# A 64-column comparison per unit moved from VectorE to GpSimd, and fewer normalisation batches, in a two-layer graph kernel

## Chip, cores and metric

The kernel runs on one core of one Trainium2 chip. The metric is the device time of one execution in microseconds (us). Engines are named TensorE (PE in the profile), VectorE (DVE), ScalarE (ACT), GpSimd (POOL) and SyncE (SP, here only a queue that issues DMAs).

## The reference

`x` holds 100000 nodes of 128 features; there are 50000 edges `(src, dst, type)`, sorted by `dst`. Cut to what matters:

```python
h = relu(layernorm(x))                                   # first layer
c = concat(h[src], h[dst], relation[type]) @ W1 + b1
b = leaky_relu(c @ w2)
alpha = softmax of b over the edges of one dst
x = x + leaky_relu(segment_sum(c * alpha, dst))

h = relu(layernorm(x))                                   # second layer
agg = segment_sum(h[src], dst)
x = x + where(node has an edge, agg, h)
```

## The kernel before

Both layers work on units of consecutive nodes, one after the other, as a software pipeline: each engine has its own instruction list, written out in the order of a step counter `s`, and semaphores tie the lists together.

**First layer.** A unit is 384 nodes (`NODES`); there are `NU` = 261. For each unit GpSimd gathers the rows of the edges' sources (two indirect DMAs of 128 rows, L1112) into one of 16 slots (`XE`). VectorE takes mean and variance of all rows (`stats`, L1223), ScalarE normalises them (`norm`, L1527 and L1530), TensorE turns, multiplies and sums.

**Second layer.** A unit is 8 groups of 128 nodes (`UG`); there are `NU2` = 98. GpSimd gathers the edges' source rows from the result of the first layer (`gather2`, L1122): five indirect DMAs of 128 rows for an even unit, four for an odd one, three for the last, into one of 8 slots (`XE2`); before it fills a slot it waits until TensorE is done with the unit that had it (`L2.y`). VectorE makes the 0/1 matrices that say which gathered row belongs to which node (`select2`, L1344): five comparisons per unit with 14 blocks of 128 columns in all, the last of them 128x256. It also takes the statistics (`stats2`) and adds TensorE's sums to the nodes (`add2`, L1458). ScalarE normalises (`norm2`, L1544 and L1549). TensorE multiplies the identity with the nodes' own rows (L1645) and each block of the 0/1 matrices with the gathered rows (L1655).

**Batches.** The step from variances to scale factors is made for several units at once: VectorE makes `var` (L1231), ScalarE a logarithm and an exponential (`roots`, L1513 and L1515), VectorE four or five small instructions (`ln_piece`, L1242 to L1257). `LNB` and `LNB2` list the batches' sizes. A batch of units `lo` to `hi` must have all its statistics at step `lo - 4` (`statistics_steps`), so a larger batch reads its last units earlier. In a step of the second layer VectorE's order is: `ln_piece` 0, `add2(s-1)`, `ln_piece` 1, `select2(s+2)`, the other pieces, `stats2`, `variances`.

GpSimd's list in the second layer is only this:

```python
for u in range(NU2):
    gather2(u)
```

`selT` is a buffer of the first layer (16 blocks of 128 columns per partition) that the second layer does not use. `row2` holds the column numbers 0 to 511 in each partition, `plc2` the place of each edge.

Of the kernel before, what the change touches and what calls it, by code (L numbers as in the profile page):

```python
# [4 lines left out]
P = 128  # L5
D = 128
# [450 lines left out]
LB = 8  # L457
SB_ = 8
# [6 lines left out]
UT = 5  # L465
LB2 = 3
XE2 = 8
XS2 = 14
FIRST = (4, 2)
ROUNDS = -(-PT // 2)  # L470
UPPER = 64
# [17 lines left out]
def gnn_two_layers(nc, x, src_e, dst_e, typ_e, rel, w1, b1, w2, out):  # L489
    f32, bf16, i32, u32 = mybir.dt.float32, mybir.dt.bfloat16, mybir.dt.int32, mybir.dt.uint32  # L490
    ALU, ACT, AX = mybir.AluOpType, mybir.ActivationFunctionType, mybir.AxisListType.X
# [16 lines left out]
    NU2 = -(-GROUPS // UG)  # L508
    NP2 = NU2 // 2
# [15 lines left out]
    with ctx:  # L525
# [6 lines left out]
        def sem(name):  # L532
            return ctx.enter_context(nc.semaphore(name))
# [17 lines left out]
        plc2 = sb("plc2", [P, PT * NP2], f32)  # L551
# [23 lines left out]
        row2 = th[:, 0, 0:4 * P]  # L575
        selT = sb("selT", [P, 4, UE, 2, P], f32)
# [42 lines left out]
        k_rows2, k_rows2T, k_tables2, k_flag2, k_row2 = sem("k_rows2"), sem("k_rows2T"), sem("k_tables2"), sem("k_flag2"), sem("k_row2")  # L619
        x_in = Ring(sem, "x_in", XS2, 32)  # L620
        gathered = Ring(sem, "gathered", XE, 16 * UE)
# [267 lines left out]
        with nc.If(flag == 0), ExitStack() as ctx2:  # L889
# [15 lines left out]
                    self.x1 = sem(f"x1_{n}")  # L905

            L1, L2 = Layer(1), Layer(2)
            turns, s_own = sem("turns"), sem("own")
            stored = Ring(sem, "stored", XS2, 32)
            tables_in = Ring(sem, "tables_in", TB, 32)  # L910
# [4 lines left out]
            def cut(sizes, most, total=NU):  # L915
                at, found = 0, []
                while at < total:
                    n = min(sizes[len(found)] if len(found) < len(sizes) else most, total - at)
                    found.append((at, at + n))
                    at += n  # L920
                return found
# [1 line left out]
            def by_unit(batches):  # L923
                return {u: j for j, (lo, hi) in enumerate(batches) for u in range(lo, hi)}

            LNB, SMB = cut((2, 2, 4, 4, 4, 4) + 29 * (LB,) + (4, 2, 2, 1), LB), cut((), SB_)
            LN_OF, SM_OF = by_unit(LNB), by_unit(SMB)
            LNB2 = cut((1, 1, 2) + 28 * (LB2,) + 2 * (2,) + 6 * (1,), LB2, NU2)
            LN2_OF = by_unit(LNB2)
            SM_END = {hi - 1: k for k, (lo, hi) in enumerate(SMB)}  # L930
            PAIRS = -(-NU // 2)
# [35 lines left out]
            def xs2_of(u):  # L967
                at = QU * UN + UG * (u % XS2)
                return xgroups[:, at:at + UG, :]
# [5 lines left out]
            def groups2(u):  # L975
                return UG if u < NU2 - 1 else UG - 2
# [4 lines left out]
            def spans2(u):  # L981

                first = u % 2 * UG
                found = []
                for k in range(u % 2 * (UT - 1), u % 2 * (UT - 1) + UT - (u == NU2 - 1)):
                    lo, hi = max(SPANS[k][0], first), min(SPANS[k][0] + SPANS[k][1], first + UG)
                    found.append((k, lo - first, hi - lo, lo - SPANS[k][0]))
                return found
# [11 lines left out]
            def _(sp):  # L1000
# [7 lines left out]
                def load_x2(q):  # L1008
# [6 lines left out]
                    else:  # L1015
                        sp.wait_ge(stored.of(NQ + q - XS2), stored.count(NQ + q - XS2))
                    for rows_, g0, g1, np_ in parts2_of(x1_d, q):
# [80 lines left out]
                for n in range(NQ + NU2 - XS2, NQ + NU2):  # L1098
                    sp.wait_ge(stored.of(n), stored.count(n))

            @block.gpsimd
            def _(pool):
                last_row = nc.gpsimd.to_reg(N - 1)

                def gather(u):
                    wait(pool, L1.nrm, u - XE + 1)
                    pool.sem_inc(turns, 1)
                    for e in range(UE):
                        if u < FIRST[e]:
                            continue  # L1110
                        j = column(u, e)
                        nc.gpsimd.indirect_dma_start(out=xe_of(u)[:, e, :], out_offset=None, in_=x,  # L1112
                                                     in_offset=bass.IndirectOffsetOnAxis(ap=idx_t[:, j:j + 1], axis=0),
                                                     bounds_check=last_row, oob_is_err=False
                                                     ).then_inc(gathered.of(u), 16)

                def gather2(u):
                    wait(pool, L2.y, u - XE2 + 1)
                    pool.sem_inc(turns, 1)
                    for k in range(tiles2(u)):  # L1120
                        j = NP2 * (u % 2 * UT + k) + u // 2
                        nc.gpsimd.indirect_dma_start(out=xe2_of(u)[:, k, :], out_offset=None, in_=x1_d,  # L1122
                                                     in_offset=bass.IndirectOffsetOnAxis(ap=idx2[:, j:j + 1], axis=0),
                                                     bounds_check=last_row, oob_is_err=False
                                                     ).then_inc(gathered.sems[u % XE2], 16)

                def window2(k):
                    if k == 0:
                        pool.wait_ge(k_borders, 2)
                    else:  # L1130
                        pool.wait_ge(k_rows2, k)
                    nc.gpsimd.indirect_dma_start(out=win2.rearrange("p c t -> p (c t)"), out_offset=None, in_=tab_d,
                                                 in_offset=bass.IndirectOffsetOnAxis(ap=at2[:, k:k + 1].bitcast(u32), axis=0)
                                                 ).then_inc(k_win2, 16)

                for u in range(NU):
                    if (u - T_WINDOW) % T_APART == 0 and 0 <= (u - T_WINDOW) // T_APART < ROUNDS:
                        window2((u - T_WINDOW) // T_APART)
                    gather(u)
                pool.wait_ge(s_c, NU)  # L1140
                nc.gpsimd.iota(row2, pattern=[[1, 4 * P]], base=0, channel_multiplier=0, allow_small_or_imprecise_dtypes=True
                               ).then_inc(k_row2, 1)
                for n in range(NQ - XS, NQ):
                    pool.wait_ge(stored.of(n), stored.count(n))
                pool.wait_ge(L1.nrm, NU)
                pool.wait_ge(k_tables2, ROUNDS)
                for u in range(NU2):
                    gather2(u)

            spare = cs[:, :, :, :].rearrange("p a b c -> p (a b c)")  # L1150
            WIDE = max(sum(n for k, g, n, c in spans2(u)) for u in (0, 1)) * P
# [6 lines left out]
            def sel2_of(u):  # L1158
                return sel2[:, u % 3, :] if u % 3 < 2 else sel2_third
# [4 lines left out]
            def _(dve):  # L1164
                v = nc.vector
# [171 lines left out]
                def select2(u):  # L1337
                    if not valid2(u):
                        return
                    wait(dve, L2.y, u - 2)  # L1340
                    at, to = 0, sel2_of(u)
                    for k, first, n, c in spans2(u):
                        j, n = NP2 * k + u // 2, n * P
                        last = v.tensor_scalar(to[:, at:at + n], row2[:, c * P:c * P + n], plc2[:, j:j + 1], None, ALU.is_equal)  # L1344
                        at += n
                    last.then_inc(L2.sel, 1)

# [244 lines left out]
            def _(pe):  # L1592
                mm, tr = nc.tensor.matmul, nc.tensor.transpose
# [46 lines left out]
                def aggregate2(u):  # L1640
                    pe.wait_ge(L2.nrm, u + 1)
                    y, half = sums2[u % 3], UG // 2
                    for b in range(2):
                        n = min(half, groups2(u) - b * half)
                        mm(y[:, b, 0:n * D], ident[:, :], own2_[:, u % 3, b * half:b * half + n, :].rearrange("p g d -> p (g d)"),  # L1645
                           start=True, stop=False, skip_group_check=True)
                    at = 0
                    pe.wait_ge(L2.sel, u + 1)
                    spans = spans2(u)
                    ends = {g: i for i, (k, first, n, c) in enumerate(spans) for g in range(first, first + n)}  # L1650
                    for i, (k, first, n, c) in enumerate(spans):
                        rows_ = shared2[:, u // 2 % 2, :] if k == UT - 1 else edge2[:, u % 3, k % UT, :]
                        for g in range(first, first + n):
                            if g < groups2(u):
                                last = mm(y[:, g // half, g % half * D:(g % half + 1) * D], sel2_of(u)[:, at:at + P], rows_,  # L1655
                                          start=False, stop=ends[g] == i, skip_group_check=True)
                            at += P
                    last.then_inc(L2.y, 1)
# [24 lines left out]
                for s in range(L1.first_step, NU + LAG + 1):  # L1683
# [9 lines left out]
                    k, at = divmod(s - T_WINDOW, T_APART)  # L1693
# [63 lines left out]
```

## Time and profile before

| | before |
|---|---|
| three runs | 1655.18, 1658.07, 1658.39 us |
| median | 1658.07 us |
| profiled execution: time / span | 1655.18 / 1651.0 us |
| busy share PE, DVE, ACT, POOL | 89%, 90%, 81%, 70% |
| first layer's steps | about 50 to 1034 us |
| second layer | about 1034 to 1651 us |

The profile is of one execution. Busy time of an engine is the time in which it executes; the gaps between instructions are listed with what ended them, and "issue" is a gap in which the engine waited for nothing that the profile shows.

### The profile page before, as it was taken

Reading aid. Unit: us, or ns where it says so; the run is one execution under the profiler, and the core shown is the slowest. Engines: PE = TensorE matmul, PEld = TensorE weight load, DVE = VectorE, ACT = ScalarE, POOL = GpSimd, SP = SyncE. Lnnn points to the kernel's source line nnn. Section 1 sums busy time; section 2 is a strip of 40 time slices with the busy share of each in tenths; the row PEclk is TensorE's granted clock in tenths of the full one; section 3 lists DMA queues with packets and bytes.
Section 4 is the critical chain, followed back from the end, with each engine's and each line's share of the span. In section 5 each row is a group of like instructions: output and inputs, shape, how many; then the busy total and the mean of one; then the engine's idle time right before and its main releaser. Section 6 shows DMA issues by size and latency. Waiting matters only on the chain.

```text
span 1651.0 us, 35081 instructions
## 1 busy us (share of the span) xinstructions
PE 1468.0 (89%) x12139; PEld 1322.9 (80%) x12139; DVE 1483.2 (90%) x4126; ACT 1337.9 (81%) x3500; POOL 1163.8 (70%) x994
## 2 busy tenths in 40 slices
PE   1599999999999999999999996378889888789897
PEld 0489999999999999999999996256667667667675
DVE  6679999999999999999999989488889888889996
ACT  0589898898989898898889883378888887888896
POOL 5678877777767878878787600777777777777771
PEclk9999999999999999999999999699999999989999
DMA  3565666666666666666666555377888888788863
GB/s 98 163 177 137 187 185 182 179 164 177 169 174 182 185 177 165 176 176 181 187 178 179 152 163 154 81 193 208 219 219 230 216 222 225 210 220 228 227 186 108
DMA packets 469368, 298.80 MB, mean 181 GB/s; under 512 B 35662, under 2 KB 438084, under 8 KB 469190
## 3 DMA queue, kind: packets, MB, share of 16 engines
q1 hardware_dynamic: 433942, 243.28, 53.4%
q0 software_dynamic: 35248, 53.28, 12.8%
q8 instruction: 95, 1.56, 0.4%
q14 instruction: 83, 0.68, 0.1%
HBM read 203.78 MB, written 104.34 MB: 187 GB/s over the span
## 4 chain that ended last, share of the span: by engine, by line
PE 55%; DVE 14%; POOL 10%; issue 6%; ACT 6%; DMA 5%; SPq 1%; DVEq 0%; POOLq 0%
POOL xe L1122 7%; PE c_p L1618 7%; PE t_p L1604 6%; PE c_p L1619 6%; PE c_p L1621 5%; DVE st L1223 4%; POOL xn L1122 3%; PE t_p L1601 3%; PE t_p L1606 3%; PE y_p L1634 3%; PE t_p L1605 3%; PE y_p L1636 3%; ACT cs L1544 3%; PE y_p L1635 3%; PE y_p L1637 3%
## 5 line engine op out<-in xcount | busy, mean ns | idle before, releaser
L1112 POOL DMA_INDIRECT xe<-in_x,idx_t x516 | 678.8, 1316 | 208.4 <-issue 150.1
L1122 POOL DMA_INDIRECT xe<-x_d,idx x332 | 337.7, 1017 | 133.9 <-issue 128.7
L1527 ACT ACTIVATE an<-xn,nbias,rstd 128x128 f32<-128x128 f32 x783 | 326.6, 482 | 3.1 <-DVE nbias L1257 3.1
L1223 DVE BATCH_NORM_STATS2 st<-xn 128x6 f32<-128x256 f32 x843 | 310.1, 413 | 13.6 <-DMA xn<-x_d,idx 8.6
L1544 ACT ACTIVATE cs<-xn,nbias,rstd 128x128 f32<-128x128 f32 x782 | 310.2, 479 | 0.0
L1530 ACT ACTIVATE ae<-xe,nbias,rstd 128x128 f32<-128x128 f32 x522 | 226.2, 482 | 0.0
L1223 DVE BATCH_NORM_STATS2 st<-xe 128x6 f32<-128x256 f32 x446 | 174.3, 411 | 49.0 <-DMA xe<-x_d,idx 48.9
L1618 PE MATMUL c_p<-w1a,th 128*128 128x129 f32 x1044 | 216.0, 289 | 0.0
L1619 PE MATMUL c_p<-w1b,th 128*128 128x129 f32 x1044 | 202.6, 276 | 0.0
L1333 DVE TENSOR_SCALAR sel<-row,plc_t,alpha 128x256 f32<-128x256 bf16 x522 | 194.4, 413 | 3.4
L1562 ACT ACTIVATE cs<-c_p 128x258 f32<-128x258 f32 x261 | 100.3, 384 | 95.1 <-PE c_p L1623 92.5
L1621 PE MATMUL c_p<-relk,ot 128*128 128x129 bf16 x1566 | 176.8, 221 | 0.0
L1645 PE MATMUL y_p<-cs,ident 128*128 128x512 f32 x132 | 83.5, 765 | 97.3 <-ACT cs L1549 57.0
L1604 PE MATMUL t_p<-selT,an 128*128 128x256 f32 x522 | 159.0, 387 | 5.6 <-DVE selT L1310 5.6
L1619 PEld LDWEIGHTS c_p<-w1b,th 128*128 128x128 f32 x1044 | 159.4, 193 | 0.0
L1618 PEld LDWEIGHTS c_p<-w1a,th 128*128 128x128 f32 x1044 | 158.8, 192 | 0.0
L1556 ACT ACTIVATE th<-t_p 128x512 f32<-128x512 f32 x261 | 150.6, 577 | 3.6 <-PE t_p L1606 3.5
L1568 ACT ACTIVATE lr<-y_p 128x390 f32<-128x390 f32 x261 | 125.3, 480 | 20.2 <-PE y_p L1637 20.2
L1621 PEld LDWEIGHTS c_p<-relk,ot 128*128 128x128 bf16 x1566 | 133.5, 99 | 6.8
L1122 POOL DMA_INDIRECT xn<-x_d,idx x108 | 110.0, 1019 | 32.9 <-issue 30.2
L1645 PEld LDWEIGHTS y_p<-cs,ident 128*128 128x128 f32 x132 | 27.4, 231 | 123.8 <-ACT cs L1549 59.9
L1450 DVE TENSOR_TENSOR xn<-xn,lr 128x768 f32<-128x768 f32 x131 | 124.2, 948 | 0.0
(207 smaller groups left out, 3698.1 us busy)
## 6 DMA issues: line engine op xcount, KB each, us to landing
xn<-in_x SPq DMA_DIRECT2D x130, 384.0 KB, 6.1
x_d<-xn SPq DMA_DIRECT2D x130, 384.0 KB, 7.6
xn<-x_d SPq DMA_DIRECT2D x194, 256.0 KB, 4.5
out<-xn SPq DMA_DIRECT2D x194, 256.0 KB, 3.2
plr<-place_d SPq DMA_DIRECT2D x65, 256.0 KB, 3.7
tyr<-types_d SPq DMA_DIRECT2D x65, 256.0 KB, 5.5
xe<-in_x,idx_t POOLq DMA_INDIRECT x522, 3.5
xe<-x_d,idx POOLq DMA_INDIRECT x332
```

Source lines behind the costliest of these rows:

```text
L1112: nc.gpsimd.indirect_dma_start(out=xe_of(u)[:, e, :], out_offset=None, in_=x, in_offset=bass.IndirectOffsetOnAxis(ap=idx_t[:, j:j + 1], ax ...
L1122: nc.gpsimd.indirect_dma_start(out=xe2_of(u)[:, k, :], out_offset=None, in_=x1_d, in_offset=bass.IndirectOffsetOnAxis(ap=idx2[:, j:j + 1], ...
L1223: return v.bn_stats(st[:, j % 2, c:c + 2, :].rearrange("p c t -> p (c t)"), rows_.rearrange("p r d -> p d r"))
L1333: last = v.tensor_scalar(sel[:, u % 4, e, :], row[:, :], plc_t[:, j:j + 1], alpha[:, k % 2, UE * at + e:UE * at + e + 1], ALU.is_equal, AL ...
L1527: a(an[:, u % 2, i, :], xs_of(u)[:, i, :], ACT.Relu, bias=nbias[:, j % 2, c:c + 1], scale=rstd[:, j % 2, c:c + 1])
L1530: last = a(ae[:, u % 2, e, :], xe_of(u)[:, e, :], ACT.Relu, bias=nbias[:, j % 2, c:c + 1], scale=rstd[:, j % 2, c:c + 1])
L1544: a(own2_[:, u % 3, g, :], xs2_of(u)[:, g, :], ACT.Relu, bias=nbias[:, j % 2, c:c + 1], scale=rstd[:, j % 2, c:c + 1])
L1556: a(th[:, u % 2, :], t_p[:, u % 2, :], ACT.Copy).then_inc(s_ev, 1)
L1604: mm(to[:, SLOTS:2 * SLOTS], an[:, u % 2, 1, :], one[:, P:3 * P], start=True, stop=False, skip_group_check=True)
L1618: mm(to, th[:, u % 2, e * P:(e + 1) * P], w1a[:, :], start=True, stop=False)
L1619: mm(to, th[:, u % 2, SLOTS + e * P:SLOTS + (e + 1) * P], w1b[:, :], start=False, stop=False)
L1621: mm(to, ot[:, u // QU % 2, 0, edges], relk[:, part_, :], start=False, stop=False)
```

## The change

For every unit of the second layer but the last, the last of the 14 blocks of the 0/1 matrix is no longer made by VectorE as part of a 128x256 comparison. VectorE makes columns 0 to 63 of it (`HERE`) in an instruction of its own, GpSimd columns 64 to 127 in an instruction behind the unit's gathers, both into a new ring of 8 blocks, `last2`, that lies in `selT`. TensorE waits for GpSimd's half (`s_last2`) ahead of the multiplication with this block. GpSimd waits once for `row2`. The batches of the first layer go from (2, 2, 4, 4, 4, 4), 29 of 8 and (4, 2, 2, 1) to (2, 2, 4, 4), 30 of 8 and (4, 2, 2, 1). Those of the second layer go from (1, 1, 2), 28 of 3, two of 2 and six of 1 to (1, 1, 2), 30 of 3 and (2, 1, 1).

```diff
+HERE = 64
...
+            s_last2 = sem("last2")
...
-            LNB, SMB = cut((2, 2, 4, 4, 4, 4) + 29 * (LB,) + (4, 2, 2, 1), LB), cut((), SB_)
+            LNB, SMB = cut((2, 2, 4, 4) + 30 * (LB,) + (4, 2, 2, 1), LB), cut((), SB_)
...
-            LNB2 = cut((1, 1, 2) + 28 * (LB2,) + 2 * (2,) + 6 * (1,), LB2, NU2)
+            LNB2 = cut((1, 1, 2) + 30 * (LB2,) + (2, 1, 1), LB2, NU2)
...
+            last2 = selT[:, :, :, :, :].rearrange("p u e h s -> p (u e h) s")[:, 0:XE2, :]
...
+                def select_last2(u):
+                    if u == NU2 - 1:
+                        return
+                    k, first, n, c = spans2(u)[-1]
+                    j = NP2 * k + u // 2
+                    nc.gpsimd.tensor_scalar(last2[:, u % XE2, HERE:P], row2[:, (c + n - 1) * P + HERE:(c + n) * P], plc2[:, j:j + 1], None, ALU.is_equal
+                                            ).then_inc(s_last2, 1)
...
+                pool.wait_ge(k_row2, 1)
                 for u in range(NU2):
                     gather2(u)
+                    select_last2(u)
...
-                    for k, first, n, c in spans2(u):
+                    for i, (k, first, n, c) in enumerate(spans2(u)):
+                        if i == UT - 1:
+                            n -= 1
                         j, n = NP2 * k + u // 2, n * P
                         last = v.tensor_scalar(to[:, at:at + n], row2[:, c * P:c * P + n], plc2[:, j:j + 1], None, ALU.is_equal)
+                        if i == UT - 1:
+                            last = v.tensor_scalar(last2[:, u % XE2, 0:HERE], row2[:, c * P + n:c * P + n + HERE], plc2[:, j:j + 1], None,
+                                                   ALU.is_equal)
                         at += n
...
                         for g in range(first, first + n):
+                            one = sel2_of(u)[:, at:at + P]
+                            if i == UT - 1 and g == first + n - 1:
+                                pe.wait_ge(s_last2, u + 1)
+                                one = last2[:, u % XE2, :]
                             if g < groups2(u):
-                                last = mm(y[:, g // half, g % half * D:(g % half + 1) * D], sel2_of(u)[:, at:at + P], rows_,
+                                last = mm(y[:, g // half, g % half * D:(g % half + 1) * D], one, rows_,
                                           start=False, stop=ends[g] == i, skip_group_check=True)
```

## Rows read from the trace of the kernel before

**Rows 1.** Busy us (x instructions) of PE, PEld, DVE, ACT, POOL by stretch; clock, DMA.
```profile
200.00:400.00 200.00, 199.74 (x1909) 194.11 (x1907) 195.09 (x528) 179.76 (x467) 153.65 (x112) 1.00 0.64 174
...
1400.00:1600.00 200.00, 176.78 (x1090) 138.69 (x1088) 178.83 (x490) 170.70 (x454) 153.94 (x152) 0.95 0.80 217
```

**Rows 2.** Waits of GpSimd, 1034.5 to 1616.1: us in total, times, longest.
```profile
POOL xe L1122 <- issue: 128.7, 315, 33.0
POOL xn L1122 <- issue: 30.2, 99, 0.3
POOL xe L1122 <- PE t_p L1655: 1.8, 6, 0.3
...
POOL xn L1122 <- PE c_p L1655: 0.6, 2, 0.3
```

**Rows 3.** GpSimd's groups in the second layer: busy us, mean ns, idle before.
```profile
L1122 POOL DMA_INDIRECT xe<-x_d,idx x332 | 337.7, 1017 | 133.9 <-issue 128.7 <-PE t_p L1655 1.8 <-PE c_p L1655 1.8
L1122 POOL DMA_INDIRECT xn<-x_d,idx x108 | 110.0, 1019 | 32.9 <-issue 30.2 <-PE y_p L1655 1.2 <-PE t_p L1655 0.9
```

**Rows 4.** Timeline of GpSimd (start, duration), first and last gather and some between.
```profile
1001.03 0.56 POOL L1141 IOTA th<- 128x512 f32 x1 [58.02 <-PE c_p L1623]
...
1034.58 1.00 POOL L1122 DMA_INDIRECT xe<-x_d,idx  x1 [32.98 <-issue]
...
1302.94 1.61 POOL L1122 DMA_INDIRECT xe<-x_d,idx  x1 [0.30 <-issue]
...
1563.51 1.00 POOL L1122 DMA_INDIRECT xe<-x_d,idx  x1 [0.30 <-issue]
...
1604.49 1.00 POOL L1122 DMA_INDIRECT xn<-x_d,idx  x1 [0.30 <-issue]
...
1615.09 1.00 POOL L1122 DMA_INDIRECT xe<-x_d,idx  x1 [0.30 <-issue]
```

**Rows 5.** Waits of other engines in the same stretch.
```profile
PE y_p L1645 <- ACT cs L1549: 55.7, 14, 6.9
DVE st L1223 <- DMA xe<-x_d,idx: 48.9, 21, 8.7
```

**Rows 6.** The chain that ended last, 1034 to 1616, shares by line.
```profile
by line: POOL xe L1122 19.5%; issue 14.5%; POOL xn L1122 9.1%; ACT cs L1544 7.7%; DMA xe<-x_d,idx 7.6%; DVE st L1223 6.9%; PE y_p L1655 5.8%; PE y_p L1645 4.6%; ACT cs L1549 4.0%; PE c_p L1655 3.9%; DVE cs L1344 2.8%; PE c_p L1645 2.3%; PE 
```

**Rows 7.** Timeline of the start: GpSimd's arithmetic, a cast and the gather it releases.
```profile
1.33 0.29 POOL L721 TENSOR_SCALAR_AFFINE_SELECT ident<-ident 128x128 f32<-128x128 f32 x1 [0.17 <-POOL ident L720]
...
2.73 0.14 POOL L729 MEMSET small<- 128x67 f32 x1
...
26.12 0.15 DVE L841 CAST xn<-xn 87x1 int32<-87x1 f32 x1
...
26.57 1.26 POOL L743 DMA_INDIRECT xn<-tab_d,xn  x1 [2.72 <-DVE xn L841]
```

**Rows 8.** VectorE's groups by shape, 1040 to 1651: the select.
```profile
L1344 DVE TENSOR_SCALAR cs<-th,plc 128x256 f32<-128x256 f32 x127 | 45.1, 355 | 0.0
...
L1344 DVE TENSOR_SCALAR cs<-th,plc 128x512 f32<-128x512 f32 x64 | 31.7, 495 | 0.0
```

**Rows 9.** Timeline of VectorE: one select of five pieces, merged.
```profile
1302.77 1.67 DVE L1344 TENSOR_SCALAR cs<-th,plc 128x256 f32<-128x256 f32 x5
```

**Rows 10.** Timelines of three engines at the first layer's start.
```profile
92.95 1.00 POOL L1112 DMA_INDIRECT xe<-in_x,idx_t  x1 [0.30 <-issue]
...
94.43 0.20 DVE L1231 TENSOR_SCALAR var<-st 128x42 f32<-128x42 f32 x1
...
96.24 0.23 ACT L1513 ACTIVATE lnv<-var 128x42 f32<-128x42 f32 x1
```

**Rows 11.** Timeline of VectorE at the end of the second layer.
```profile
1567.41 1.09 DVE L1223 BATCH_NORM_STATS2 st<-xe 128x6 f32<-128x256 f32 x3 [0.18 <-DMA xe<-x_d,idx]
...
1612.14 0.20 DVE L1242 TENSOR_TENSOR tiny<-var,rstd 128x42 f32<-128x42 f32 x1 [0.58 <-ACT rstd L1515]
...
1629.77 0.75 DVE L1223 BATCH_NORM_STATS2 st<-xe 128x6 f32<-128x256 f32 x2
```

## Prediction

> **What bounds the kernel now.** I read the table of busy time by stretches first [rows 1]. It shows two regimes. In the first layer TensorE is busy 199.7 of 200 us, so there only TensorE's work counts. In the second layer no engine looks full: TensorE 88%, VectorE 89%, ScalarE 85%, GpSimd 77%. Four engines near each other and none at the top is the picture in which one must ask what the idle time of each is.
>
> For GpSimd the answer is in the list of its waits [rows 2] and in its groups [rows 3]. It issues 440 indirect gathers of 1.02 us each. The idle ahead of them is nearly all "issue", 0.30 us each (the one of 33.0 us is the start of the layer). The waits for TensorE, which frees the gathers' slots, are 26 in six entries, of which the first and the last stand there, with 7.9 us in all (the idle less the issue in [rows 3]), and none is longer than the same 0.3 us. The timeline of the engine [rows 4] says it once more: the first gather starts at 1034.58 and the last at 1615.09, which is 439 intervals in 580.5 us, 1.322 us each, against 1.30 for one gather of 1.00 and its gap of 0.30. So GpSimd never stops: a unit of the second layer has 4.5 gathers, 4.5 x 1.32 = 5.9 us, and that is the layer's pace. The "77%" is an artefact of gaps not counted as busy. The waits of the others agree with it: VectorE waits 48.9 us for gathered rows, and TensorE for ScalarE, which is behind VectorE [rows 5]. The chain that ended last, read over this stretch, runs through these gathers for 28%, and through their gaps for 14% [rows 6]; no other engine's line has as much.
>
> **The change part by part.**
>
> *The added GpSimd instruction.* For 97 of the 98 units GpSimd now makes a 128x64 comparison behind the gathers of the unit. It waits for nothing, but it stands in the queue in which the next unit's gathers stand. Everything said above applies to it: what it occupies is added to the pace. Its price is not in the trace, since GpSimd does no arithmetic in the second layer. Nearest rows [rows 7]: a memset of 128x67 takes 0.14 us, and only writes; a select that reads and writes 128x128 takes 0.29. A piece of 64 columns that reads and writes lies between; I take 0.22, nearer the reading one, because it also fetches a scalar per partition. 97 x 0.22 = 21.3 us. The lower bound is nothing: the 0.30 us gap is also seen when a gather is released by a semaphore (VectorE's cast ends at 26.27, the gather starts at 26.57), so it is a start-up of the gather, and a short instruction might run inside it. The upper bound is 0.29 and a gap more that the alternation makes, 0.59 or 57 us. That the alternation costs code loading is unlikely: the first gather after the only other GpSimd instruction nearby, the iota, took 1.00 like all others [rows 4].
>
> The Trainium skill, GPSIMD Engine Reference, sections "Performance pitfalls for Q7 kernels" and "Specifications", gives 1.03 to 2.03 cycles per element for a compare at 1.2 GHz; from this I estimate 0.05 to 0.11 us for 64 columns, with a dispatch on top. By it the term would be 5 to 11 us and 97 dispatches, below my 21.3; no row here shows a comparison on GpSimd.
>
> *The VectorE side.* Of the select of a unit, one 128x256 piece becomes 128x128, and one of 128x64 is added. So VectorE does 64 columns less, but one instruction more. Pieces of 512 and 256 columns take 0.50 and 0.36 us [rows 8], so 64 columns are 0.04 us or a little less; five in a row take 1.67 us [rows 9] for 1792 columns, which at the slope of 0.55 ns a column leaves about 0.14 for each instruction. Net +0.1 us a unit, 10 us of VectorE in all. It is covered by VectorE's idle 0.6 us a unit (11% of 5.9) [rows 1]. With that cover gone it would be those 10 us. It takes no load off the engine either: the change is not a relief for VectorE in any unit.
>
> *The new wait of TensorE.* It waits for the comparison ahead of the last block of a unit. GpSimd issues that right behind the unit's gathers, and the normalised rows that TensorE needs anyway come from these gathers, via their landing, the statistics, the roots and ScalarE. For the last unit that is from 1616 to 1641 us [rows 4, 11]. The wait is always satisfied: nothing. No queue behind it is held.
>
> *Batches of the second layer.* 39 become 36, all among the last 13 units. A batch costs VectorE five or six small instructions (five starts of about 0.2) and a wait of 0.57 for the roots, about 1.7 us; three are 5 us. Do they come back at the end? Follow the last unit. The statistics of unit 97 stay at step 93, in a batch of one. What follows it, from its last statistics at 1630.5 to the end at 1651, has the same instructions in the same order: nothing. Ahead of it the batch of 94 and 95 must now have the rows of unit 95 at step 89, where unit 95 was read at step 91. Its last gather starts at 1604.49 [rows 4]; it lands 2.9 us after it ends (for unit 88: issue ended 1564.5, read at 1567.41 [rows 11]), at 1608.4. Four steps follow to step 93, two with a batch (about 7 us) and two with neither batch nor statistics (3.1 us), 5.3 on average as TensorE's 4.9 a unit also asks, so unit 97 is done at 1609.4 + 21 = 1630.5. That is when it was done before. What the fewer batches save is spent on reading two steps earlier: nothing, with -5 as the bound.
>
> *Batches of the first layer.* Two batches of 4 (units 12 to 19) become one of 8, that must be ready when the first of the two was: its variances started at 94.43, and ScalarE took them up at 96.24 [rows 10]. Now unit 19 must be in. Its second gather ends at 93.95 and lands 3 to 4 us later, at 97 to 98, so the variances are at 98 to 99, and ScalarE, which is without a pause there, waits 2 to 3 us, with TensorE behind it. One batch less gives ScalarE 0.47 back. Net +2 us, bounds 0 and +3. The later first layer has no slack to take it back, TensorE being full [rows 1].
>
> **Sum.** The profiled execution took 1655.18 us: + 21.3 (GpSimd) + 0 (VectorE, TensorE, the end) + 2 = 1678.5. It is the fastest of the three runs; their median is 2.9 above it. On the median: 1681.
>
> **The rivals.**
>
> *Port collisions.* VectorE's select and GpSimd's instruction disturb one another. For it: a gather that began 0.17 us after a select took 1.61 instead of 1.00 [rows 4, 9]. Against it: the mean gather is 1.02, though selects run for 1.67 of each 5.9 us. A comparison that reads and writes all the time may be hit harder: if it starts within a select (28%) and waits half of it (0.83), it is 0.23 a unit more, 22 us: 1703. If it waits only for the piece then running (0.2 on average), it is 5 us, and the forecast stands. The Trainium skill, SBUF - State Buffer, section "Two separate sides", says that GpSimd and a VectorE instruction that uses both ports lock each other out for a whole instruction; the stretched gather fits that, and no row tells whether the lock is let go between pieces.
>
> *Hidden in the gap.* The comparison runs in the 0.30 us ahead of the next gather. Then the pace stays at 5.9, and only the first layer's +0 to +2 remains: 1659. For it: unit boundaries, with a semaphore increment and a wait, have the same 0.30 as gaps within a unit. Against it: gathers and arithmetic share the engine, and the gap follows the end of one instruction.
>
> *Faster, by the fewer batches.* If the comparison is hidden, and the end is paced by VectorE and its batches rather than by the last gathers (unit 97 is read at 1629.77 [rows 11], 10.8 us after it landed), three batches less give up to 5 us: 1653. It decides once the comparison costs less than 0.03 us a unit. Without that it is swallowed.
>
> *GpSimd is not the sole limit.* The slots of the gathers come from TensorE, and its waits are just short of visible. If the ring of 8 units has a length of its own, some of the added time is absorbed: +8, 1666. Against it: 26 waits of 0.3 us [rows 2], which is the ordinary gap, in 98 units, so mostly the slot was free.
>
> **How the numbers follow.** Forecast (1672 to 1694) 0.50; collisions or a second gap (1694 to 1715) 0.20; partly absorbed 0.10; hidden 0.12; faster 0.08. The range leaves out the far ends of both sides: 1654 to 1706. 0.2% is 3.3 us, about what a measurement can tell here. Slower: 0.50 + 0.20 + 0.10 - 0.01 = 0.79; same: 0.12 and that 0.01 = 0.13; faster 0.08.
>
> **What the profile after would show.** GpSimd: 97 comparisons of 0.2 us, and a first-to-last gather distance of 580.5 + 21 = 602 us; if hidden, 581. VectorE's waits for gathered rows grow from 48.9 to about 60 or 70. The select in six pieces takes 1.77. TensorE's last block shows no wait for GpSimd. A pause of ScalarE of 2 to 3 us at 96. The distance from the last gather's start to the end stays at 36 us. The prediction is wrong if that first distance does not grow, or if it grows by more than 35.

## Result and the profile after

The changed kernel takes 1709.34 us (median of 5, 1706.94 to 1710.43) against 1658.07 us before; the ratio is 1.0315 with a 95% interval of 1.0303 to 1.0326. It is 51 us slower. Slower was forecast, but with 23 us, and the time lies 3 us above the range.

The table of stretches (us busy of PE, PEld, DVE, ACT, POOL) for the same two stretches as in [rows 1]:

```profile
200.00:400.00 200.00, 199.74 (x1912) 194.27 (x1911) 194.78 (x529) 179.57 (x467) 155.74 (x113) 1.00 0.64 176
...
1400.00:1600.00 200.00, 163.75 (x982) 126.25 (x981) 164.59 (x471) 151.10 (x399) 162.97 (x169) 0.92 0.74 200
```

The first layer is as it was. In the second all engines but GpSimd got idler: TensorE from 177 to 164 us, VectorE from 179 to 165, ScalarE from 171 to 151, while GpSimd rose from 154 to 163. That is what a slower pacemaker looks like. GpSimd's groups in the second layer, the answer to [rows 3]:

```profile
L1126 POOL DMA_INDIRECT xe<-x_d,idx x332 | 345.2, 1040 | 121.8 <-issue 118.2 <-PE c_p L1678 0.9 <-PE t_p L1678 0.6
L1126 POOL DMA_INDIRECT xn<-x_d,idx x108 | 112.6, 1043 | 28.2 <-issue 26.9 <-PE c_p L1678 0.6 <-PE t_p L1678 0.5
L1136 POOL TENSOR_SCALAR selT<-th,plc 128x64 f32<-128x64 f32 x97 | 60.0, 619 | 3.6
```

The new group takes 60.0 us, 0.619 us for each comparison, where I had put 0.22. The idle less the issue, which is GpSimd's wait for TensorE, fell from 7.9 to 4.9 us in these groups of gathers, so the slots came in time. The waits, the answer to [rows 2] and [rows 5] (us in total, times, longest):

```profile
POOL xe L1126 <- issue: 118.2, 295, 34.4
DVE st L1237 <- DMA xe<-x_d,idx: 77.1, 35, 9.2
```

VectorE's wait for gathered rows grew from 48.9 to 77.1. None of TensorE's waits in this profile is for GpSimd. The chain that ended last, 1040 to 1680 us, as in [rows 6]:

```profile
by line: POOL xe L1126 33.4%; issue 16.8%; POOL xn L1126 10.7%; POOL selT L1136 5.9%; ACT cs L1563 4.8%; PE y_p L1678 4.8%; PE y_p L1664 4.7%; DMA xe<-x_d,idx 4.4%; PE c_p L1678 3.4%; ACT cs L1568 2.6%; DMA xn<-x_d,idx 2.1%; PE c_p L1664 1.
```

Gathers had 29% of it and have 44%, the comparisons 6%. The timeline of GpSimd, the answer to [rows 4]: the first gather, the first comparison with its neighbours, the last gather.

```profile
1039.98 1.01 POOL L1126 DMA_INDIRECT xe<-x_d,idx  x1 [34.44 <-issue]
...
1045.22 1.00 POOL L1126 DMA_INDIRECT xe<-x_d,idx  x1 [0.30 <-issue]
1046.27 0.47 POOL L1136 TENSOR_SCALAR selT<-th,plc 128x64 f32<-128x64 f32 x1
1046.91 1.09 POOL L1126 DMA_INDIRECT xe<-x_d,idx  x1 [0.17 <-issue]
...
1675.71 1.01 POOL L1126 DMA_INDIRECT xe<-x_d,idx  x1 [0.30 <-issue]
```

This splits the profiled execution's growth (span 1651.0 to 1707.7, +56.7 us) into three. The first gather starts 5.4 us later (1034.58 to 1039.98). From the first to the last gather it is 635.7 us instead of 580.5: +55.2, or 0.57 for each comparison. From the last gather's start to the end of the span it is 32.0 us instead of 35.9: -3.9.

What one comparison costs when nothing disturbs it can be read from the three middle rows. It starts 0.05 after the gather's end, takes 0.47, the next gather starts 0.17 later and takes 1.09 instead of 1.00. That is 0.69 + 0.09 where there was a gap of 0.30: +0.48. The rest, to 0.57, comes from comparisons that take longer. Here is the longest. VectorE's five selects, in one row, run from 1220.30 to 1221.90, and the comparison, started 0.04 us behind the first of them, ends at 1221.45.

```profile
1220.30 1.60 DVE L1360 TENSOR_SCALAR sel<-th,plc 128x256 f32<-128x256 f32 x5
1220.34 1.11 POOL L1136 TENSOR_SCALAR selT<-th,plc 128x64 f32<-128x64 f32 x1
...
1221.81 0.25 DVE L1362 TENSOR_SCALAR selT<-th,plc 128x64 f32<-128x64 f32 x1
```

### The profile page after: what moved, and what is told of

The parts are those of the page before. It is cut to its first block, busy times and chain, and to the rows that moved or that the text cites. A ratio compares the mean times of both kernels' runs of the same rounds, so it can differ in the third digit from the quotient of the medians.

```text
span 1707.7 us, 35232 instructions
## 1 busy us (share of the span) xinstructions
PE 1488.0 (87%) x12139; PEld 1331.8 (78%) x12139; DVE 1496.2 (88%) x4200; ACT 1339.7 (78%) x3492; POOL 1234.7 (72%) x1091
## 3 DMA queue, kind: packets, MB, share of 16 engines
q0 software_dynamic: 35248, 53.28, 12.4%
## 4 chain that ended last, share of the span: by engine, by line
PE 52%; POOL 19%; DVE 9%; issue 8%; ACT 4%; DMA 3%; SPq 0%; POOLq 0%; DVEq 0%
POOL xe L1126 13%; PE c_p L1637 6%; PE c_p L1638 6%; PE t_p L1623 6%; PE c_p L1640 4%; POOL xn L1126 4%; PE t_p L1620 3%; PE y_p L1653 3%; PE t_p L1625 3%; PE y_p L1655 3%; PE y_p L1656 3%; PE y_p L1654 3%; PE t_p L1624 3%; POOL selT L1136 2%; ACT cs L1563 2%
## 5 line engine op out<-in xcount | busy, mean ns | idle before, releaser
L1126 POOL DMA_INDIRECT xe<-x_d,idx x332 | 345.2, 1040 | 121.8 <-issue 118.2
L1237 DVE BATCH_NORM_STATS2 st<-xe 128x6 f32<-128x256 f32 x446 | 174.4, 412 | 77.2 <-DMA xe<-x_d,idx 77.1
L1664 PE MATMUL y_p<-cs,ident 128*128 128x512 f32 x132 | 93.0, 843 | 127.1 <-ACT cs L1568 84.7
L1532 ACT ACTIVATE lnv<-var 128x42 f32<-128x42 f32 x74 | 17.4, 235 | 168.2 <-DVE var L1245 168.2
```

The costliest lines, as they stand in the source:

```text
L1237: return v.bn_stats(st[:, j % 2, c:c + 2, :].rearrange("p c t -> p (c t)"), rows_.rearrange("p r d -> p d r"))
```

## Experiments

All but the first three keep both old batch lists; those three change one list and nothing else. The seven on other instructions or widths are edits of the split alone. The kernels with a constant, a memset, a select by position or a copy, and those without VectorE's selects, fill the 0/1 matrix with other data, so their sums are not the reference's; they are for timing only. Medians are of the kernel and of the kernel before on the same chip, which had 1656.8 to 1658.6 us there. "Distance" is the time from the first to the last gather's start in the second layer, 580.5 us before. It comes from one profiled execution each; in the five kernels here that add nothing to GpSimd's queue and keep VectorE's selects it lies between 580.0 and 583.1, so a difference of 3 us between two distances can be chance.

**The first layer's batches alone.**

```diff
-            LNB, SMB = cut((2, 2, 4, 4, 4, 4) + 29 * (LB,) + (4, 2, 2, 1), LB), cut((), SB_)
+            LNB, SMB = cut((2, 2, 4, 4) + 30 * (LB,) + (4, 2, 2, 1), LB), cut((), SB_)
```

> The kernel before with the first layer's new batch list alone. Theory A (unit 19 must be in before the batch of 8 can be made, ScalarE waits 3.9 us for it and nothing gives it back, since TensorE is full afterwards): the time grows by 3 to 5 us. Theory B (the 5.4 us by which the second layer began later in the changed kernel are mostly the jitter of loads at the start and the drain at the end of the layer): 0 to 2 us.

1658.19 us, ratio 1.0002 (0.9993 to 1.0011). ScalarE's timeline shows the pause at the batch of 8, which is without wait in [rows 10]:

```profile
98.23 0.24 ACT L1513 ACTIVATE lnv<-var 128x42 f32<-128x42 f32 x1 [2.08 <-DVE var L1231]
```

The pause is there, but at most 1.8 us reach the end. The start of the second layer varies more than this from one profiled execution to the next: 1033.9 to 1038.7 over the kernels here that have the old list. The start at 1039.98 in the profile after lies 1.3 us above all of these, but with at most 1.8 us from the batches most of its 5.4 us must be such variation: theory B.

**The second layer's batches alone.**

```diff
-            LNB2 = cut((1, 1, 2) + 28 * (LB2,) + 2 * (2,) + 6 * (1,), LB2, NU2)
+            LNB2 = cut((1, 1, 2) + 30 * (LB2,) + (2, 1, 1), LB2, NU2)
```

> The kernel before with the second layer's new batch list alone. Theory A (the end is paced by VectorE and its batches, and three batches less shorten it, as the distance from the last gather to the end shrank from 35.9 to 32.0 us in the changed kernel): 2 to 5 us faster. Theory B (that distance shrank only because the late gathers let the other engines catch up; with gathers at the old pace it stays): within 1 us of before.

1654.18 us, ratio 0.998 (0.9971 to 0.9989): 3.5 us faster, theory A. Of the kernels here with the reference's sums it is the only one that beats the one before, and so the one to keep. The distance is 580.8 as before, and from the last gather to the end it is 33.5 us instead of 35.9. VectorE's timeline, the last statistics of unit 95 and the variances of the last three batches:

```profile
1607.11 2.07 DVE L1223 BATCH_NORM_STATS2 st<-xn 128x6 f32<-128x256 f32 x6
...
1611.84 0.18 DVE L1231 TENSOR_SCALAR var<-st 128x42 f32<-128x42 f32 x1
...
1622.04 0.18 DVE L1231 TENSOR_SCALAR var<-st 128x42 f32<-128x42 f32 x1
...
1628.74 0.19 DVE L1231 TENSOR_SCALAR var<-st 128x42 f32<-128x42 f32 x1
```

Unit 95 has its statistics at 1609.2 without a wait for its rows, about where I had put them (1609.4). The last variance, unit 97's, is at 1628.74, where it was at 1630.55 before. The four steps between take 19.5 us, 4.9 each. From that variance to the end it is 20.5 us in both kernels.

**A batch less again**, (1, 1, 2), 31 of 3 and 1:

```diff
-            LNB2 = cut((1, 1, 2) + 28 * (LB2,) + 2 * (2,) + 6 * (1,), LB2, NU2)
+            LNB2 = cut((1, 1, 2) + 31 * (LB2,) + (1,), LB2, NU2)
```

> The kernel before with the second layer's batches (1, 1, 2), 31 of 3 and 1, the first layer's list as before: a batch less again than in the new list. Theory A (the end is paced by VectorE's work per batch): 4 to 6 us below before, 1 to 2 below the new list. Theory B (the batch of 94 to 96 must wait for the second last unit's gathers, and that costs what the batch saves): the same as the new list, 3 to 4 us below before.

1658.47 us, ratio 1.0006 (0.9997 to 1.0015): neither theory, the gain is gone. The batch of units 94 to 96 needs the rows of unit 96 at step 90, and VectorE waits for them; later it waits for ScalarE, which is behind with norms:

```profile
1617.13 1.10 DVE L1223 BATCH_NORM_STATS2 st<-xe 128x6 f32<-128x256 f32 x3 [2.26 <-DMA xe<-x_d,idx]
...
1633.66 0.20 DVE L1242 TENSOR_TENSOR tiny<-var,rstd 128x42 f32<-128x42 f32 x1 [3.86 <-ACT rstd L1515]
```

From the last gather to the end it is 38.6 us.

**The split alone.** The diff of the change without its two batch lists.

> The whole split between VectorE and GpSimd with both old batch lists. Theory A (GpSimd sets the pace, and each comparison adds 0.57 us to its queue): 97 x 0.57 = 55 us slower, less 0 to 4 at the end, and the gathers from first to last take 635 us. Theory B (a good part of the loss comes from the batches in company with the split): under 45 us slower.

1708.25 us, ratio 1.0303 (1.0286 to 1.032), distance 635.1: theory A. The split alone makes the loss.

**VectorE makes both halves.**

```diff
                 for u in range(NU2):
                     gather2(u)
-                    select_last2(u)
...
-                            last = v.tensor_scalar(last2[:, u % XE2, 0:HERE], row2[:, c * P + n:c * P + n + HERE], plc2[:, j:j + 1], None,
+                            last = v.tensor_scalar(last2[:, u % XE2, :], row2[:, c * P + n:c * P + n + P], plc2[:, j:j + 1], None,
...
-                                pe.wait_ge(s_last2, u + 1)
```

> As the split, with old batch lists, but VectorE makes all 128 columns of the last block in an instruction of its own, GpSimd makes nothing, and TensorE doesn't wait for it. Theory A (only GpSimd's queue counts, VectorE's additional instruction lies in its idle time): within 2 us of before, gathers from first to last 581 us. Theory B (VectorE is the second limit, and its additional 0.1 to 0.15 us a unit reaches the end): 10 us or more slower.

1658.83 us, ratio 1.001 (1.0001 to 1.0019), distance 580.0: theory A. A sixth VectorE instruction in a unit and the separate buffer cost about 1.7 us (the interval is 0.2 to 3.1), and nothing in the pace.

**8 and 128 columns on GpSimd.** `HERE = 120`, and `HERE = 0` with VectorE's sixth instruction left out.

```diff
-HERE = 64
+HERE = 120
```

> As the split with old batch lists, but GpSimd makes 8 columns of the block and VectorE 120. Theory A (the comparison's cost is nearly all fixed: start and end of an instruction between gathers, reading a scalar, waiting for VectorE's port): 0.4 us a unit or more, 40 to 48 us slower than before; the undisturbed comparison takes about 0.40 instead of 0.47 us. Theory B (the cost goes with the columns): under 20 us slower.

1692.5 us, ratio 1.0206 (1.0189 to 1.0224), distance 619.5.

> As the split with old batch lists, but GpSimd makes all 128 columns of the block and VectorE none, so VectorE has five instructions a unit as before, and 128 columns less. Theory A (mostly fixed cost, 1 ns a column): 56 to 62 us slower than before. Theory B (the cost goes with the columns, 0.57 us for 64): about 105 us slower.

1719.33 us, ratio 1.0371 (1.0353 to 1.0388), distance 649.7. The comparison's durations (minimum, median, maximum in ns) in the one and the other:

```profile
L1136 POOL TENSOR_SCALAR selT<-th,plc x97: 314/335/1080, 1041.0 to 1650.7; 128x8 f32<-128x8 f32 x97
```

```profile
L1136 POOL TENSOR_SCALAR selT<-th,plc x97: 620/631/1128, 1042.2 to 1682.0; 128x128 f32<-128x128 f32 x97
```

For the split it is 462/524/1090. The minimum is 0.31, 0.46 and 0.62 us for 8, 64 and 128 columns: about 0.29 fixed and 2.5 to 2.6 ns a column. The distance agrees: +0.40, +0.56 and +0.71 us a unit. Of 8 columns theory A is nearer (34 us against its 40 to 48, but against under 20 of theory B), though the undisturbed comparison took 0.31 and not its 0.40. Of 128 columns the time fits theory A (61 us against 56 to 62), but a column costs 2.5 ns and not its 1, and the distance grew by 69 us. The hit in the time is partly luck: from the last gather to the end it is 29.9 us there, 6.0 less than before.

**A constant in the place of the edge's place.**

```diff
-                    nc.gpsimd.tensor_scalar(last2[:, u % XE2, HERE:P], row2[:, (c + n - 1) * P + HERE:(c + n) * P], plc2[:, j:j + 1], None, ALU.is_equal
+                    nc.gpsimd.tensor_scalar(last2[:, u % XE2, HERE:P], row2[:, (c + n - 1) * P + HERE:(c + n) * P], 5.0, None, ALU.is_equal
```

> As the split with old batch lists, but GpSimd compares its 64 columns with the constant 5 instead of the edge's place, so that part of the 0/1 matrix is other data and the sums are not the reference's. Theory A (reading one scalar per partition costs GpSimd a good part of the 0.47 us): the undisturbed comparison falls to 0.2 us, and the time to 25 to 35 us above before. Theory B (the scalar is cheap): within 5 us of the split, 45 to 52 us above before.

1712.65 us, ratio 1.0323 (1.0306 to 1.0341), distance 638.9: not faster than the split, theory B, though 2 us above its bound of 52. GpSimd's timeline:

```profile
1049.70 1.01 POOL L1126 DMA_INDIRECT xe<-x_d,idx  x1 [0.30 <-issue]
1050.78 0.37 POOL L1136 TENSOR_SCALAR selT<-th 128x64 f32<-128x64 f32 x1
1051.42 1.09 POOL L1126 DMA_INDIRECT xe<-x_d,idx  x1 [0.27 <-issue]
```

The comparison looks 0.10 us shorter, but the gap behind it is 0.10 longer. From the gather's end to the next one's start it is 0.71, in the split 0.69. Durations alone would have misled.

**Other instructions in the same place.** A memset, a select by position (the kind that I had priced the comparison from), and a copy, each of 64 columns and 97 times.

```diff
-                    nc.gpsimd.tensor_scalar(last2[:, u % XE2, HERE:P], row2[:, (c + n - 1) * P + HERE:(c + n) * P], plc2[:, j:j + 1], None, ALU.is_equal
-                                            ).then_inc(s_last2, 1)
+                    nc.gpsimd.memset(last2[:, u % XE2, HERE:P], 0.0).then_inc(s_last2, 1)
```

> As the split with old batch lists, but GpSimd writes zeros to its 64 columns and reads nothing, so the sums are not the reference's. Theory A (an instruction that only writes is short, 0.14 us as at the start of the kernel, and waits less for VectorE's port): 5 to 20 us above before. Theory B (any GpSimd instruction between gathers costs about the same, by what surrounds it): 40 us or more above before.

1660.78 us, ratio 1.0017 (1.0007 to 1.0026), distance 584.4. That is 2 to 3 us, less than theory A's 5. GpSimd's timeline:

```profile
1039.15 0.99 POOL L1126 DMA_INDIRECT xe<-x_d,idx  x1 [0.30 <-issue]
1040.13 0.18 POOL L1136 MEMSET selT<- 128x64 f32 x1
1040.47 1.00 POOL L1126 DMA_INDIRECT xe<-x_d,idx  x1 [0.16 <-issue]
```

Between the gathers there are now 0.33 us, where there were 0.30. The memset runs inside the gap. So the gap is partly free for others: this is the rival "hidden in the gap", true for a short instruction.

```diff
+                    nc.gpsimd.affine_select(out=last2[:, u % XE2, HERE:P], in_=row2[:, (c + n - 1) * P + HERE:(c + n) * P], compare_op=ALU.not_equal, fill=1.0,
+                                            base=0, pattern=[[-1, P - HERE]], channel_multiplier=1).then_inc(s_last2, 1)
```

> As the split with old batch lists, but GpSimd fills its 64 columns with the kind of select that the prediction took its price from (a select by position, reading and writing), so the sums are not the reference's. Theory A (the kind of operation was priced wrong: such a select is cheap, the comparison is dear): it takes 0.15 to 0.25 us there and the time is 0 to 12 us above before. Theory B (what is dear is any instruction of GpSimd that reads, once it stands between gathers beside a busy VectorE): it takes 0.4 us or more, and the time is 35 us or more above before.

1670.04 us, ratio 1.0078 (1.0054 to 1.0102), distance 593.3: theory A, just above its bounds (12.4 us, and 0.26 us for one).

```profile
1040.44 0.99 POOL L1126 DMA_INDIRECT xe<-x_d,idx  x1 [0.30 <-issue]
1041.43 0.26 POOL L1136 TENSOR_SCALAR_AFFINE_SELECT selT<-th 128x64 f32<-128x64 f32 x1
1041.85 1.01 POOL L1126 DMA_INDIRECT xe<-x_d,idx  x1 [0.16 <-issue]
```

It takes 0.26, close to my 0.22, and adds only 0.13 us a unit (12.8 us / 97) since the gap behind it is 0.16 instead of 0.30.

```diff
+                    nc.gpsimd.tensor_copy(last2[:, u % XE2, HERE:P], row2[:, (c + n - 1) * P + HERE:(c + n) * P]).then_inc(s_last2, 1)
```

> As the split with old batch lists, but GpSimd copies 64 columns of the column numbers, the least that reads and writes, so the sums are not the reference's. Theory A (the comparison itself, not the reading, is dear): 0 to 12 us above before. Theory B (reading is dear): 35 us or more above before.

1668.66 us, ratio 1.0068 (1.0046 to 1.0089), distance 593.3: theory A, and the same price as the select. Reading isn't what is dear, the comparison with a scalar is. Whether it is the comparing or any such instruction with a scalar (a multiplication, say) that is dear, no run here tells.

**Two comparisons of 32 columns.** TensorE's wait then counts two increments for each unit.

```diff
-                    nc.gpsimd.tensor_scalar(last2[:, u % XE2, HERE:P], row2[:, (c + n - 1) * P + HERE:(c + n) * P], plc2[:, j:j + 1], None, ALU.is_equal
-                                            ).then_inc(s_last2, 1)
+                    for lo, hi in ((HERE, HERE + 32), (HERE + 32, P)):
+                        nc.gpsimd.tensor_scalar(last2[:, u % XE2, lo:hi], row2[:, (c + n - 1) * P + lo:(c + n - 1) * P + hi], plc2[:, j:j + 1],
+                                                None, ALU.is_equal).then_inc(s_last2, 1)
```

> As the split with old batch lists, but GpSimd makes its 64 columns in two instructions of 32, one behind the other. Theory A (of the comparison's undisturbed 0.47 us the 0.3 that don't go with the columns are latency, which a second comparison right behind it shares): gathers from first to last take 635 to 643 us, 50 to 58 us above before. Theory B (the 0.3 us are occupancy, paid by each instruction): 25 to 30 us more, some 660 us and 75 to 80 us above before.

1727.95 us, ratio 1.0434 (1.0418 to 1.045), distance 657.8; 71 us above before. It is near theory B, a little under its bounds (25 us more, 75 above before): 22.7 us / 97 = 0.23 us for the second instruction, with no more columns than the one had. So most of the fixed 0.29 is occupancy, which each instruction pays, and not latency that a neighbour could share.

**Without VectorE's selects.** From unit 3 on a memset of one column stands for VectorE's comparisons of a unit, five in the kernel before and six in the split. Each of the two kernels has two timed executions.

```diff
                     at, to = 0, sel2_of(u)
+                    if u >= 3:
+                        v.memset(to[:, 0:1], 0.0).then_inc(L2.sel, 1)
+                        return
```

> The kernel before without VectorE's selects of the second layer from unit 3 on (one memset of one column stands in for each), so most of the 0/1 matrices are stale and the sums are not the reference's. Base for the next. Theory A (gathers are stretched a little by the selects): mean gather 1.00 instead of 1.02 us, gathers from first to last 572 to 574 us instead of 580.5. Theory B (no collisions with selects): 580 us.

1638.98 us, ratio 0.99 (0.9882 to 0.9918), distance 571.1, mean gather 0.996 us.

> The split with old batch lists and without VectorE's selects from unit 3 on, GpSimd's comparison kept; the sums are not the reference's. Theory A (the comparison costs 0.47 us undisturbed, what it takes beyond that is waiting for VectorE's selects): all comparisons take 0.46 to 0.48 us, and the gathers take 97 x 0.47 = 46 us longer than without selects and comparison. Theory B (the spread from 0.46 to 1.1 us has another cause, as the gathers' own transfers): the mean stays at 0.60 us and the difference at 55 us.

1683.64 us, ratio 1.017 (1.0151 to 1.0188), distance 619.5. GpSimd's comparisons:

```profile
L1136 POOL TENSOR_SCALAR selT<-th,plc x97: 462/467/528, 1041.6 to 1651.4; 128x64 f32<-128x64 f32 x97
```

The spread is gone: the longest takes 0.53 instead of 1.11. The difference of the two distances is 48.4 us, 0.50 a unit, theory A; the times differ by 44.7 us. So of the split's 54.6 us about 48 are the undisturbed comparison and about 6, give or take the 3 of a distance, come from collisions with the selects. The selects cost the gathers 9.4 us in the kernel before already (580.5 - 571.1).

That net 6 hides larger parts. The comparisons (x times, busy us, mean ns), in the split and without the selects:

```profile
L1136 POOL TENSOR_SCALAR selT<-th,plc 128x64 f32<-128x64 f32 x97 | 58.1, 599 | 3.6
```

```profile
L1136 POOL TENSOR_SCALAR selT<-th,plc 128x64 f32<-128x64 f32 x97 | 45.5, 469 | 3.6
```

Counted one by one in the split's trace, 44 of the 97 comparisons overlap no select; they take 0.46 to 0.51 us. The other 53 overlap at least one and take 0.71 on average. Together they are 12.6 us longer. Of that, 5.1 us come back in the gap behind the comparison (16.2 us in all without selects, 11.1 with them), and 1.3 in the gathers, which the selects lengthen by 8.1 us here and by 9.4 without the comparison.

## Why the prediction was wrong

**What bounds the kernel** was right. GpSimd issues without a pause, and what is added to its queue reaches the end. In nine kernels with something added, the distance grew by 4 to 77 us and the time followed: +3.9 and +2 for the memset, +54.6 and +50.5 for the split, +77.3 and +71 for two pieces. Apart from the memset, 86 to 97% of the distance arrived in the time. In the six kernels with one or two comparisons and VectorE's selects, part of the rest is a shorter end: 29.9 to 34.3 us from the last gather, where I had said that it stays at 36. What catches up there is not shown. The reading to learn from is [rows 2] and [rows 4]: an engine at 77% was the pacemaker.

**The comparison's price is the step that failed**: "I take 0.22". The forecast itself named a growth of the distance by more than 35 us as the sign of being wrong, and it grew by 55. The comparison measured 0.50 undisturbed (no_selects_pool less no_selects) and 0.57 in the changed kernel, 55 us instead of 21. The runs split the miss in two. The kind of operation was wrong: the select in the row I went by [rows 7] takes 0.26 for 64 columns in that place, the comparison 0.47. And the sum took a duration for a cost: what counts is the distance between the gathers around it. That was 0.13 for the select of 0.26, because it used the gap, but 0.48 for the comparison of 0.47, which used the gap too and made the next gather 0.09 longer. The two parts work against each other, and with the right duration of 0.47 and my way of adding I would have come to 46 us. The upper bound of 0.59 a unit held, but the range was cut 9 us below what it gives. The time falls where "collisions or a second gap" stood with 0.20 (1694 to 1715), but neither made it: collisions gave some 6 us, and the gap of 0.30 became two of 0.04 and 0.16.

The estimate from the Trainium skill, GPSIMD Engine Reference, section "Performance pitfalls for Q7 kernels", was further off. Its 1.03 to 2.03 cycles per element are of the loop body (compare, then select) of a kernel written for GpSimd's cores, and this is a built-in instruction. The runs show 2.5 to 2.6 ns a column, some 3.0 cycles at the 1.2 GHz of the section "Specifications", and 0.29 us fixed.

**Port collisions** were named as a rival with 22 us, or 5 if only the piece then running is waited for. They exist, with some 6 us net: the spread from 0.46 to 1.11 us disappears with the selects. In the timeline above the comparison, 1.11 us long instead of 0.47, outlasts three of the five selects beside it (1.60 us for five), so in such a case it waits for more than one piece. Collisions are not rare, 53 of 97 comparisons in the split; the net is small because the mean lengthening is 0.24 us for those, and because half of it comes back in the next gap and the gathers. That what they collide on is a port no run here tests by itself. The Trainium skill's page SBUF - State Buffer, section "Two separate sides", says that GpSimd and a VectorE instruction in a 2-port mode lock each other out of a shared pair of ports for a whole instruction. The trace agrees in that comparisons get longer only beside selects; the delay of 0.64 us in the longest case is more than the one select then running (0.35 us) can give.

**Hidden in the gap** was given 0.12. It is false for the comparison, nearly true for the memset.

**GpSimd is not the sole limit** was given 0.10. Its mechanism, slots that come late, is not seen: GpSimd's waits for TensorE fell from 7.9 to 4.9 us.

**VectorE's side and TensorE's wait** were right at nothing. With VectorE making everything the time grew by about 1.7 us, its select in six pieces takes 1.76 us in the timeline above (forecast 1.77), and TensorE has no wait for GpSimd in the profile after.

**The second layer's batches** were costed at nothing with -5 as the bound, and give -3.5 us when alone. The step that failed is the last, "5.3 on average" for the four steps to unit 97: they took 4.9, so unit 97 was done at 1628.7 and not at 1630.5. It was also added up wrongly, as two steps of 7 and two of 3.1 us are 5.05 on average, which gives 1629.6. These 1.8 us are all of the profiled execution's gain (span 1651.0 to 1649.2); the rest of the 2.4 us between last gather and end is a last gather that started 0.6 later. The medians differ by 3.5 us; where the other 1.7 arise, one profile of each doesn't show. In the changed kernel, where gathers are late, little of it is left: 32.0 us from the last gather to the end against 33.0 with the split alone.

**The first layer's batches** were costed at +2. The pause of ScalarE is there (2.1 us, 3.9 in the profile after); on the time it is +0.5, with an interval of -1.2 to +1.8. Where the rest of the pause went is not shown.

The parts measured alone sum to +50.5 - 3.5 + 0.5 = 47.5 us, and the change to 51.3; the intervals of the two overlap at the edge. What stays open is what decides how long a collision lasts, and why a comparison with a scalar occupies GpSimd for 0.29 us before its first column, when a copy of 64 columns is done in 0.25.

## What to carry to other kernels

Find the engine that never waits before the one with the highest busy share: gaps that the profile calls "issue" belong to its work. Price an instruction in a busy queue by the distance between its neighbours' starts, measured with that kind of operation; a row of another kind can be off by two or more. And time the parts of a bundle one by one: here a gain of 3.5 us was shipped together with a loss of 50.

## What the runs showed of the hardware

The gap of 0.30 us between two indirect gathers takes a memset of 0.17 us almost whole (+0.03 to +0.04 us), while a comparison of 8 columns costs 0.40 there. On GpSimd a comparison with a scalar of 64 columns (0.46 us) takes nearly twice as long as a copy or a select by position (0.25), and a gather that follows one takes 1.09 us instead of 1.00, which it does not after a copy (1.02) or a memset (1.00), all medians. A constant scalar moves 0.10 us from the comparison's duration into the gap behind it and saves nothing.
